# Expert slots of a mixture-of-experts kernel: plain fp32 matmuls in place of split fp32r ones

### Which function is being tuned?

```python
def _L0_ffn_ref(x, W_gate, We_gate, We_in, We_out):      # 8 experts, top 2, D=128, F=512
    h = x.reshape(T, D)
    probs = softmax(h @ W_gate)
    topw, topi = top_k(probs, 2);  topw = topw / sum(topw)
    w_full = zeros((T, E)).at[arange(T)[:, None], topi].add(topw)
    # for each expert:
    hid = silu(h @ Wg) * (h @ Wi)
    acc = acc + hid @ Wo * we[:, None]

x = x + 0.5 * _L0_ffn_ref(_layernorm(x), ...)
x = x + _L0_attn_ref(_layernorm(x), ...)
x = x + 0.5 * _L0_ffn_ref(_layernorm(x), ...)
```

### What does the change do?

Expert weights are loaded straight into `w_exp` as plain fp32 (the staging buffer and the two splits are gone). Rows and hidden rows are copied out of PSUM once, as plain fp32: rows on ScalarE, hidden rows on VectorE, the result on ScalarE. Gate and up are one matmul each, down is four of 128 columns.

```diff
-WE = 3072
+WE = 1536
...
-        w_exp = sb("w_exp", [P, E, WE], f32r)
+        w_exp = sb("w_exp", [P, E, WE])
...
-        xT_split = sb("xT_split", [P, 512], f32r)
+        xT_all = sb("xT_all", [P, 2 * P])
+        hT_all = sb("hT_all", [P, 2 * F])
...
-                sp.dma_start(stage[:, r, 0:1024].rearrange("p (k f) -> p k f", k=2),
-                             w_gate_up[e:e + 1].rearrange("e k p f -> p (e k) f")).then_inc(w_raw[r], 16)
...
+                sp.dma_start(w_exp[:, e, 0:1024].rearrange("p (k f) -> p k f", k=2),
+                             w_gate_up[e:e + 1].rearrange("e k p f -> p (e k) f")).then_inc(w_loaded, 16)
...
-                    for e in LO_POOL:
-                        low_part(pool, e).then_inc(w_lo_pool, 1)
...
-                if f == 0:
-                    for e in range(2, E):
-                        high_part(act, e)
...
# slots, ScalarE
-                    act.activation(xg_h[:, (c + 1) % 2, :], xg_p, ACT.Copy).then_inc(q.xgh, 1)
+                    act.activation(xT_sb[:, (c + 1) % 2, :], xg_p, ACT.Copy).then_inc(q.xTs, 1)
...
-                if ok(c - 1):
-                    act.wait_ge(q.hT, j)
-                    wait(act, q.outp, j - 2)
-                    act.activation(hT_h[:, (c - 1) % 2, :], hT_p[(c - 1) % 2], ACT.Copy).then_inc(q.hTh, 1)
...
-                    act.activation(yB[:, :], y_p[:, D:2 * D], ACT.Copy).then_inc(q.yB, 1)
+                    wait(act, q.stored[c % 2], slot_half_no(it, c - 2) * 16)
+                    act.activation(y_out[:, c % 2, :], y_p, ACT.Copy).then_inc(q.y, 1)
...
# routing, VectorE (the same for parts 1 and 7)
-            if f == 0:
-                low_part(dve, 0).then_inc(w_lo_dve, 1)
...
# slots, VectorE
-                    dve.tensor_tensor(xg_l[:, (c + 1) % 2, :], xg_p, xg_h[:, (c + 1) % 2, :].bitcast(f32),
-                                      ALU.subtract).then_inc(q.xgl, 1)
...
-                    dve.tensor_tensor(hT_l[:, (c - 1) % 2, :], hT_p[(c - 1) % 2], hT_h[:, (c - 1) % 2, :].bitcast(f32),
-                                      ALU.subtract).then_inc(q.hTl, 1)
+                    dve.tensor_copy(hT_sb[:, (c - 1) % 2, :], hT_p[(c - 1) % 2]).then_inc(q.hTs, 1)
...
-                    dve.tensor_tensor(y_out[:, c % 2, :], y_p[:, 0:D], yB[:, :], ALU.add).then_inc(q.y, 1)
...
# slots, TensorE
-                        pe.matmul(dst, xh, flat[:, ds(w_up + base, F)], start=True, stop=False)
-                        pe.matmul(dst, xh, flat[:, ds(w_up + (base + F), F)], start=False, stop=False)
-                        pe.matmul(dst, xl, flat[:, ds(w_up + base, F)], start=False, stop=True).then_inc(done, 1)
+                        pe.matmul(dst, xT, flat[:, ds(w_up + base, F)], start=True, stop=True).then_inc(done, 1)
...
                     for k in range(4):
-                        for part, src in enumerate((hT_h, hT_l)):
-                            ins = pe.matmul(y_p, src[:, r, P * k:P * (k + 1)], flat[:, ds(w_down + (2048 + 256 * k), 2 * D)],
-                                            start=(k == 0 and part == 0), stop=(k == 3 and part == 1))
+                        ins = pe.matmul(y_p, hT_sb[:, r, P * k:P * (k + 1)], flat[:, ds(w_down + (2 * F + D * k), D)],
+                                        start=(k == 0), stop=(k == 3))
```

More of the change, by code:

```diff
@@ L170, in macaron_kernel @@
         v_st = xn_v[:, :].rearrange("p (r b c d) -> p r b c d", r=4, b=NB, c=NC)
-        stage = big[:, 0:4 * 1536].rearrange("p (r c) -> p r c", r=4)
         ge = big[:, 6144:6144 + COPIES * (SLOTS + 1) // 2].bitcast(bf16).rearrange("p (m j) -> p m j", m=COPIES)
@@ L181, in macaron_kernel @@
         prob = big[:, :].rearrange("p (a b c s) -> p a b c s", a=2, b=NB, c=2)
[L182 to L185, removed]
+        hT_sb = hT_all[:, :].rearrange("p (r c) -> p r c", r=2)
+        xT_sb = xT_all[:, :].rearrange("p (r c) -> p r c", r=2)
         xr_h, xr_l = ([stack[:, 1024 * (r + 1) + 512 * part:1024 * (r + 1) + 512 * (part + 1)] for r in range(2)]
@@ L208, in macaron_kernel @@
         xg_p = PVB[:, 0:P]
-        y_p = MISC[:, 0:2 * D]
+        y_p = MISC[:, 0:D]
         logit_p = MISC[:, 256:512].rearrange("p (k h e) -> p k h e", k=TILES, h=2)
-        x_loaded, small_loaded, w_raw = sem("x_loaded"), sem("small_loaded"), [sem(f"w_raw{i}") for i in range(4)]
+        x_loaded, small_loaded, w_loaded = sem("x_loaded"), sem("small_loaded"), sem("w_loaded")
         init_ready, zeroed, hop_init = sem("init_ready"), sem("zeroed"), sem("hop_init")
@@ L216, in macaron_kernel @@
         const_ready, pool_step = sem("const_ready"), sem("pool_step")
-        w_hi_done, w_lo_dve, w_lo_pool = sem("w_hi_done"), sem("w_lo_dve"), sem("w_lo_pool")
-        LO_DVE, LO_POOL = (0, 1, 7), (2, 3, 4, 5, 6)
         small_hi, small_done = sem("small_hi"), sem("small_done")
@@ L233, in __init__ @@
                 self.rank, self.slotw = sem(f"rank_{f}"), sem(f"slotw_{f}")
-                self.xgT, self.xgh, self.xgl, self.gate = (
-                    sem(f"xgT_{f}"), sem(f"xgh_{f}"), sem(f"xgl_{f}"), sem(f"gate_{f}"))
+                self.xgT, self.xTs, self.gate = sem(f"xgT_{f}"), sem(f"xTs_{f}"), sem(f"gate_{f}")
                 self.up, self.silu, self.h, self.hT = (
                     sem(f"up_{f}"), sem(f"silu_{f}"), sem(f"h_{f}"), sem(f"hT_{f}"))
-                self.hTh, self.hTl, self.outp, self.yB = (
-                    sem(f"hTh_{f}"), sem(f"hTl_{f}"), sem(f"outp_{f}"), sem(f"yB_{f}"))
+                self.hTs, self.outp = sem(f"hTs_{f}"), sem(f"outp_{f}")
                 self.y, self.half, self.combined = (
@@ L263, in macaron_kernel @@
         a_pool_step, a_ob, a_bn, a_rec = map(sem, ("a_pool_step", "a_ob", "a_bn", "a_rec"))
[L265 to L280, removed]
         class Steps:
@@ L300, in expert_weights @@
             def expert_weights(e):
-                r = e % 4
-                if e >= 4:
-                    wait_low_part(sp, e - 4)
-                sp.dma_start(stage[:, r, 0:1024].rearrange("p (k f) -> p k f", k=2),
-                             w_gate_up[e:e + 1].rearrange("e k p f -> p (e k) f")).then_inc(w_raw[r], 16)
-                sp.dma_start(stage[:, r, 1024:1536].rearrange("p (c d) -> p c d", c=4),
-                             w_down[e:e + 1].rearrange("e (c p) d -> p (e c) d", p=P)).then_inc(w_raw[r], 16)
+                sp.dma_start(w_exp[:, e, 0:1024].rearrange("p (k f) -> p k f", k=2),
+                             w_gate_up[e:e + 1].rearrange("e k p f -> p (e k) f")).then_inc(w_loaded, 16)
+                sp.dma_start(w_exp[:, e, 1024:1536].rearrange("p (c d) -> p c d", c=4),
+                             w_down[e:e + 1].rearrange("e (c p) d -> p (e c) d", p=P)).then_inc(w_loaded, 16)
             for e in range(4):
@@ L560, in slots_pool @@
             pool.wait_ge(zeroed, 16)
-            if f == 0:
-                pool.wait_ge(w_lo_dve, len(LO_DVE))
-            else:
+            if f == 1:
                 pool.wait_ge(a_pv, 2 * TILES)
@@ L651, in scalar_program @@
                 split_act(act, f, 1)
-                if f == 0:
-                    for e in range(2):
-                        high_part(act, e)
                 route_act(act, f)
-                if f == 0:
-                    for e in range(2, E):
-                        high_part(act, e)
                 slots_act(act, f)
@@ L661, in scalar_program @@
                     attention_act(act)
[L663 to L671, removed]
         def split_act(act, f, batch):
@@ L703, in turn @@
                     act.activation(s_act[:, c % 2, :], gate_p[c % 2], ACT.Silu).then_inc(q.silu, 1)
-                if ok(c - 1):
-                    act.wait_ge(q.hT, j)
-                    wait(act, q.outp, j - 2)
-                    act.activation(hT_h[:, (c - 1) % 2, :], hT_p[(c - 1) % 2], ACT.Copy).then_inc(q.hTh, 1)
                 if ok(c - 2):
                     act.wait_ge(q.outp, j - 1)
-                    wait(act, q.y, j - 2)
-                    act.activation(yB[:, :], y_p[:, D:2 * D], ACT.Copy).then_inc(q.yB, 1)
+                    wait(act, q.stored[c % 2], slot_half_no(it, c - 2) * 16)
+                    act.activation(y_out[:, c % 2, :], y_p, ACT.Copy).then_inc(q.y, 1)
             slot_turns(act, turn)
@@ L915, in route_dve @@
             dve.tensor_tensor(sel[:, :, :], one1[:, :, :], one2[:, :, :], ALU.add).then_inc(q.sel, 1)
-            if f == 0:
-                low_part(dve, 1).then_inc(w_lo_dve, 1)
             dve.wait_ge(q.exp2, 1)
@@ L960, in route_dve @@
                                   col[:, :].unsqueeze(1).to_broadcast(mr), ALU.is_equal).then_inc(q.hot, 1)
-            if f == 0:
-                low_part(dve, 7).then_inc(w_lo_dve, 1)
             link(dve.tensor_tensor(se[:, :, :], incl[0:1, :].unsqueeze(1).to_broadcast([1, SLOTS, E]),
@@ L988, in turn @@
                 j = slot_no(it, c)
-                if ok(c + 1):
-                    dve.wait_ge(q.xgh, j + 2)
```

(29 more changed lines are left out.)

### Where does the old version spend its time?

One profiled execution on the slowest core, in us unless ns is written; L12 is line 12 of the kernel. 1 busy time (PEld: TensorE's weight loads), 2 busy tenths in 40 slices (PEclk: granted clock), 3 DMA queues, 4 the chain that ended last, 5 costly groups with the idle time before them and its releaser, 6 DMA issues.

```text
span 674.1 us, 12777 instructions
## 1 busy us (share of the span) xinstructions
PE 528.2 (78%) x3440; PEld 364.6 (54%) x3441; DVE 451.7 (67%) x979; ACT 359.5 (53%) x675; POOL 307.1 (46%) x658
## 2 busy tenths in 40 slices
PE   0601699999943899999999999998631599999960
PEld 0501588888842454445444544442331488888860
DVE  4699366666632888888888888881338466566645
ACT  1350355555521137888888888889410255555530
POOL 4373588888842112222222233111320478888840
PEclk9999999999985559999999999999855599999995
DMA  8660011111113343544455444410121011111106
GB/s 270 209 196 1 24 44 47 44 46 44 47 37 87 80 89 83 130 116 102 111 114 116 99 105 118 113 37 24 49 81 44 24 37 48 42 44 47 43 32 187
DMA packets 110375, 54.07 MB, mean 80 GB/s; under 512 B 72896, under 2 KB 96832, under 8 KB 110336
## 3 DMA queue, kind: packets, MB, share of 16 engines
q1 hardware_dynamic: 105216, 43.10, 25.3%
q0 software_dynamic: 5120, 10.50, 5.3%
HBM read 30.89 MB, written 22.68 MB: 79 GB/s over the span
## 4 chain that ended last, share of the span: by engine, by line
PE 52%; DVE 21%; issue 8%; POOL 8%; DMA 6%; ACT 3%; SPq 1%; POOLq 0%; DVEq 0%; ACTq 0%
PE S L1223 10%; PE PVB L1251 8%; PE MISC L1203 8%; DVE mx L1057 6%; PE ST L1236 4%; PE ST L1195 4%; POOL big L544 3%; PE S L1187 2%; PE S L1189 2%; PE ST L1189 2%; PE S L1188 2%; PE ST L1187 2%; PE ST L1188 2%; POOL y_tok L554 2%; DMA big<-x_tok,row_now 2%
## 5 line engine op out<-in xcount | busy, mean ns | idle before, releaser
L1057 DVE TENSOR_REDUCE mx<-S 128x1 f32<-128x512 f32 x256 | 170.9, 683 | 34.4 <-PE S L1223 32.6
L731 ACT ACTIVATE big<-ST 128x1024 f32<-128x1024 f32 x128 | 130.4, 1021 | 26.0 <-PE ST L1236 24.2
L1223 PE MATMUL S<-stack,qz 128*128 128x512 f32 x256 | 123.7, 491 | 8.1 <-DVE mx L1057 3.0
L1203 PE MATMUL MISC<-w_exp,stack 128*128 x640 | 95.8, 292 | 2.7 <-DVE big L1006 2.7
L997 DVE TENSOR_TENSOR big<-ST,big 128x512 f32<-128x512 f32 x80 | 55.3, 692 | 61.3 <-ACT big L703 46.1
L1223 PEld LDWEIGHTS S<-stack,qz 128*128 128x128 f32 x256 | 51.9, 204 | 78.5 <-DVE mx L1057 47.5
L544 POOL DMA_INDIRECT big<-x_tok,row_now x80 | 80.3, 1004 | 13.6 <-issue 13.6
L554 POOL DMA_INDIRECT y_tok<-big,row_now x80 | 79.9, 999 | 12.6 <-issue 9.7
L1203 PEld LDWEIGHTS MISC<-w_exp,stack 128*128 128x128 f32 x640 | 81.2, 189 | 3.5 <-issue 3.5
L1236 PE MATMUL ST<-stack,kz 128*128 128x512 f32 x256 | 82.5, 405 | 0.6 <-ACT big L731 0.2
L1000 DVE TENSOR_TENSOR stack<-ST,stack 128x512 fp32r<-128x512 f32 x80 | 55.4, 692 | 25.2 <-ACT stack L707 25.2
(11 more groups left out here) (164 smaller groups left out, 869.6 us busy)
## 6 DMA issues: line engine op xcount, KB each, us to landing
stack<-qk_hop SPq DMA_DIRECT2D x16, 512.0 KB, 4.0
qk_hop<-qk_hl SPq DMA_DIRECT2D x96, 64.0 KB, 2.0
big<-in_w_gate_up SPq DMA_DIRECT2D x8, 512.0 KB, 5.0
x_tok<-xn_v SPq DMA_DIRECT2D x4, 1024.0 KB, 6.8
att_hop<-o_sb SPq DMA_DIRECT2D x16, 256.0 KB, 4.2
qz<-qk_hop SPq DMA_DIRECT2D x64, 48.0 KB
big<-in_w_down SPq DMA_DIRECT2D x8, 256.0 KB, 5.4
yg<-y_tok SPq DMA_DIRECT2D x16, 128.0 KB, 2.2
```

Of the source, the lines that this page charges most:

```text
L731: act.activation(prob[:, cp, b, :, :].rearrange("p c s -> p (c s)"), ST[k % 2][:, :], ACT.Exp, scale=HD ** -0.5).then_inc(a_exp, 1)
L1057: dve.tensor_reduce(mx[:, c % 2, u:u + 1], SB[u % 2][:, :], X, ALU.max).then_inc(a_max, 1)
L1203: ins = pe.matmul(y_p, src[:, r, P * k:P * (k + 1)], flat[:, ds(w_down + (2048 + 256 * k), 2 * D)], start=(k == 0 and part == 0), stop=(k ...
L1223: pe.matmul(SB[u % 2][:, :], qz[:, b, P * ch:P * (ch + 1)], k_st(r), start=True, stop=True).then_inc(a_s, 1)
```

### What were the times without the change?

| | before |
|---|---|
| median of 3 runs | 674.77 us (673.49 to 675.44) |
| span of the profiled execution | 674.1 us |
| busy: TensorE / VectorE / ScalarE / GpSimd | 528.2 / 451.7 / 359.5 / 307.1 us |
| TensorE busy, 130 to 200 us (first slots) | 63.46 of 70.00 us, clock 0.99 |
| TensorE busy, 600 to 655 us (second slots) | 52.16 of 55.00 us, clock 1.00 |
| GpSimd busy, 130 to 200 us | 54.85 of 70.00 us |
| a gather / a scatter issued by GpSimd | 1004 / 999 ns, 80 of each |

### What happened to the run time?

Slower: a run takes 0.58% more time than it did.

The changed kernel takes 678.05 us (677.79 to 678.70, 3 runs) against 674.77 us before: ratio 1.0058, 95% interval 1.0038 to 1.0077.

What follows compares the result with a forecast made beforehand. The prediction took TensorE to set the pace in the two slot stages and summed 674.8 + 22 (slots) - 5 (VectorE's low parts) - 2 (filling and draining) + 2 (lower clock) = about 692 us, range 684 to 700.

Steps and rivals of the forecast that it cites:

- +22 and -5: Predicted terms in us: 80 slots at about +0.28 each, and VectorE's chain ahead of the first slots losing three low parts.
- the head: All that stands ahead of the first slots; VectorE's chain there was to lose three low parts, about 5 us in all.
- what bounds a slot: In the two slot stages TensorE's chain runs without a gap and sets the pace, 2.89 us a slot before the change.
- the price of a plain fp32 matmul: Gate or up matmul: two records, about 0.87 us against 0.69 for three now; +0.35 us a slot for both.
- the way to the other side: Full-width fp32 matmul is one 0.43 us record, slot about 2.4 us, GpSimd's transfers set the pace, near 650 us; faster 0.07.
- the slots' sum: Both slot stages: about +0.28 us a slot, +22 us in 80 slots, with -2 filling and draining, +2 lower clock.
- filling and draining: Both slot stages: the shorter ScalarE and VectorE chain, hidden in steady state, saves perhaps 2 us at their start and end.
- the low clock: First slots: TensorE at a lower clock adds 2 us.
- The step that failed: Ahead of the first stage, VectorE's chain loses three low parts of 1.14 + 0.60 = 1.74 us each, about 5 us.

### Why was the prediction right in its direction and wrong in its size?

**The main cause of the result.** Two effects of about the same size nearly cancel. Plain fp32 makes the slots slower by 17.3 us (692.13 us with the splits computed as before, against 674.79), and dropping the splits of the weights brings the first slots forward by 14.6 us (with the slots left as they were and the splits left out the kernel took 659.35 us, 15.4 us less). The prediction had +22 and -5. Of the 14 us between its 692 and the measured 678, the head makes 9.6, the slots 5.7, and 1.2 us that nobody counted go the other way. That the time still came out longer rests on a difference of about 2 us between two large terms, one of them misjudged by a factor of three; the right direction was in good part luck.

**Right: what bounds a slot, and the price of a plain fp32 matmul.** It said TensorE sets the pace without a gap, that a plain fp32 matmul of 512 columns would be two records of about 0.43 us where an fp32r one is one of 0.23, and that a slot would grow by 0.28 us. The two records are there, 0.86 us for a gate, and a slot went from 2.89 to 3.16 us, +0.27. This was readable beforehand from attention's value matmuls: one call of four showed eight records, 0.99 us to the next matmul. The Trainium skill, "FP8 and Floating Point Precision", section "TensorE Precision Notes", says that true fp32 is four passes through the array; the trace agrees in size, 0.86 us being 3.7 times 0.23 (it shows two records, and not what is done within them). Replacing three fp32r matmuls by one fp32 matmul therefore loses, 0.86 against 0.69 us, although there are fewer instructions.

**Right: the way to the other side did not come.** That the two records might be an artefact of the narrow column strips, with one record of 0.43 us at full width and about 650 us in all, is refuted by the 160 records for 80 gates.

**Too high by 5.7 us: the slots' sum.** It counted 80 slots at +0.28 us, 2 us off for filling and draining and 2 us on for a low clock: +22 us. TensorE became 9.75 us busier in the first stage and 9.92 in the second, and lost idle time (2.96 to 1.42 us, and 3.24 to 1.42), so the stages grew by 8.21 and 8.10 us, 16.3 together. Two things account for most of the rest. The chain before was not quite without a gap: behind the first two turns of a stage, turns longer than the usual 2.89 us cost about 3 us in both stages together (the two longest, 3.61 and 3.88 us, waited for a gather), and with the longer slots no such turn is left. And the 2 us for the low clock, for which the prediction showed no row, were about 0.4. In the first two turns of a stage an fp32r record took up to 0.43 us in place of 0.23 (in the second stage the clock granted there was 0.59; in the first the profile gives 1.00). These two turns grew by 0.46 us in the first stage and 1.01 in the second, where two later turns grow by 0.53.

**The step that failed: that VectorE's chain ahead of the first slots loses only its three low parts of 1.74 us each, about 5 us in all.** The head lost 14.6 us. The three low parts on VectorE were worth 3.5 us of it: the first ran while VectorE had to wait for the logits anyway, and behind the second and the third the work came 1.78 and another 1.73 us later. The remaining 11 us came from the five low parts on GpSimd, which stood on no chain and were given no price. While they ran, routing's small VectorE instructions with two operands in SBUF took up to 2.4 us where they take 0.2 to 0.3: a sum of 128 x 8 elements 1.97 us before the change, 0.17 after. Ten instructions were longer, by 11.9 us in all, one of them with one operand and constants (by 2.15 us); a wait of 0.95 us for TensorE, which they had covered, came back. With only the five pairs of such subtractions put back on GpSimd, results unused, the changed kernel took 688.75 us in place of 678.05, and the first slot started 11.4 us later. With memsets that kept GpSimd busy for 18.4 us in the same place it took 679.58 us, and the two-operand instructions kept their times (0.17 us for the sum). So GpSimd's subtractions held VectorE up, and for the two-operand instructions it was neither that GpSimd was busy nor that it wrote. That it is the subtractions' reading of SBUF fits all of this, but no run has GpSimd read alone.

The Trainium skill, "SBUF — State Buffer", section "Who interferes with whom", states that a VectorE instruction with two SBUF inputs contends with a GpSimd instruction that reads SBUF, not with one that only writes it. It calls the ports that the two share an exclusive lock, in which the order of issue decides who blocks. The trace agrees, with the numbers above: the held instructions ended with GpSimd's. It agrees on reductions too, which the section says never contend on this chip, and which ran in 0.29 us under GpSimd's low part.

**What misled.** The chain of waits shows the held instructions as VectorE's own work, since the profile books the hold as busy time and no wait names GpSimd. The prediction took the lengths of those rows as given. The sign was in the timeline of the kernel before all the same: 2.20 us (at 41.36 us) for an instruction of 128 x 128 elements, beside 0.29 us (at 32.31 us) for another of that size and kind.

About 1.2 us remain that lie in neither part: attention and the second routing together became 0.8 us longer and the end 0.4 us. Nothing was run on them.

### What carries over to other kernels?

Before taking work off an engine that is not on the critical path, compare the lengths of like instructions of the engine that is: if a few of one size take many times the others, look at what ran on the other engine at that moment. Moving preparatory subtractions to GpSimd "for free" beside a latency-bound VectorE chain cost this kernel 11 us. Price a plain fp32 matmul at almost four fp32r matmuls of the same columns; the three fp32r products that stand for it were cheaper here. The kernel without the splits ahead of the slots took 659.35 us, but it left out the low part of the weights: it says what the head is worth, and not that such a kernel could be used. Whether the split slots can be kept with the low parts made elsewhere was not run.

### What did the runs show of the hardware that was not expected?

- GpSimd's subtractions of 128 x 1024 and 128 x 512 elements stretch VectorE instructions by up to 2.2 us, those of 128 x 8 elements as those of 128 x 128; the hold ends with GpSimd's instruction. It goes both ways: the last low part of 128 x 1024 elements, which started at 51.82 us in the kernel before, took 3.61 us in place of 2.35, beside a two-operand instruction of VectorE that ran from 51.28 to 53.24 us.
- GpSimd's memsets hold VectorE instructions of another sort: one operand with constants, 0.17 us alone, took 1.00 us, even where it has 16 elements a partition. The same instruction took 2.32 us beside a subtraction; whether the subtraction's reads or its writes held it there was not run.
